# Embedding rows gathered with one field per partition, and ordered by ScalarE, in a compressed-interaction tower

**Profile.** How to read it: one execution, slowest core, us unless ns; L and a number is a source line. 1 busy time by engine, 2 the same in 40 slices (tenths; PEclk the granted TensorE clock), 3 DMA queues, 4 the chain that set the end, 5 groups by cost and what they waited for, 6 DMA issues and landing times.

```text
span 1168.7 us, 17419 instructions
## 1 busy us (share of the span) xinstructions
PE 1127.3 (96%) x6900; PEld 560.4 (48%) x6900; DVE 1105.9 (95%) x570; ACT 267.5 (23%) x461; POOL 946.0 (81%) x691
## 2 busy tenths in 40 slices
PE   1799999999999999999999999999999999999999
PEld 0233345363554546455463645536354453645546
DVE  0799999999999999999999999999999999999994
ACT  0012222222222221222222222222222222122221
POOL 6778888888888888888888888888888888885340
PEclk9999999999999999999999999999999999999999
DMA  3688656677665667755667765656766565775330
GB/s 104 213 277 271 188 173 203 211 239 247 202 212 147 216 217 247 247 169 176 198 212 238 247 220 154 200 192 228 247 200 222 149 215 210 247 247 165 115 73 1
DMA packets 106929, 231.99 MB, mean 199 GB/s; under 512 B 20096, under 2 KB 37776, under 8 KB 106848
## 3 DMA queue, kind: packets, MB, share of 16 engines
q1 hardware_dynamic: 53952, 160.70, 38.5%
q10 hardware_dynamic: 36512, 65.95, 19.7%
q0 software_dynamic: 16384, 4.23, 3.4%
HBM read 156.87 MB, written 8.40 MB: 141 GB/s over the span
## 4 chain that ended last, share of the span: by engine, by line
PE 86%; DVE 5%; POOL 4%; issue 3%; DMA 2%; SPq 1%; ACT 0%; DVEq 0%; POOLq 0%
PE acc L626 77%; DVE zv L428 5%; POOL emb L354 4%; PE top_ps L758 2%; PE acc L675 1%; PE top_ps L745 1%; PE top_ps L748 1%; PE top_ps L699 1%; PE top_ps L708 1%; DMA rot<-x_rows 1%; PE top_ps L766 1%; DMA emb<-tables,idx 0%; SPq L286 0%; SPq L306 0%; DMA x_rows<-x0t 0%
## 5 line engine op out<-in xcount | busy, mean ns | idle before, releaser
L428 DVE TENSOR_TENSOR zv<-x_ps,rot 128x2048 f32<-128x2048 f32 (+1 forms) x532 | 1088.0, 2114 | 22.3 <-DMA rot<-x_rows 8.3
L626 PE MATMUL acc<-zv,w_sb 128*64 128x512 f32 x3412 | 789.0, 593 | 7.8 <-DVE zv L428 7.1
L354 POOL DMA_INDIRECT emb<-tables,idx x512 | 488.3, 954 | 141.0 <-issue 135.1
L626 PEld LDWEIGHTS acc<-zv,w_sb 128*64 128x64 f32 x3412 | 318.9, 137 | 374.6 <-issue 248.7
L368 POOL TENSOR_TENSOR zp<-rot,x_rep 128x1024 f32<-128x1024 f32 x125 | 398.5, 3188 | 39.8 <-DMA x_rep<-x_sb 25.6
L486 ACT ACTIVATE x_ps<-x_rep 128x1024 f32<-128x1024 f32 x125 | 128.9, 1031 | 336.3 <-DMA x_rep<-x_sb 169.6
L626 PE MATMUL acc<-zp,w_sb 128*64 128x512 f32 x684 | 174.9, 592 | 0.0
L521 ACT ACTIVATE x_sb<-acc 128x256 f32<-128x256 f32 (+1 forms) x128 | 59.3, 490 | 343.8 <-PE acc L626 343.8
L626 PE MATMUL acc<-zv,w 128*64 128x256 f32 x1024 | 120.5, 388 | 3.6 <-DVE zv L428 3.6
L626 PEld LDWEIGHTS acc<-zp,w_sb 128*64 128x64 f32 x684 | 64.3, 137 | 82.4 <-issue 62.2
L626 PEld LDWEIGHTS acc<-zv,w 128*64 128x64 f32 x1024 | 71.3, 139 | 51.0 <-DVE zv L428 11.8
(11 more groups left out here) (49 smaller groups left out, 211.4 us busy)
## 6 DMA issues: line engine op xcount, KB each, us to landing
rot<-x_rows SPq DMA_DIRECT2D x256, 512.0 KB, 8.3
x_rep<-x_sb ACTq DMA_DIRECT2D x250, 256.0 KB
quad<-x_rows SPq DMA_DIRECT2D x30, 512.0 KB, 4.3
emb<-tables,idx POOLq DMA_INDIRECT x512
x_rows<-x0t SPq DMA_DIRECT2D x122, 64.0 KB
w_sb<-w SPq DMA_DIRECT2D x2, 512.0 KB
wt<-w_top SPq DMA_DIRECT2D x1, 512.0 KB
x_rows<-x0t ACTq DMA_DIRECT2D x6, 64.0 KB
```

Of the source, the lines that this page charges most:

```text
L354: nc.gpsimd.indirect_dma_start(emb[s % EMBS][:, i, :], None, tables, bass.IndirectOffsetOnAxis(ap=idx[:, s, i:i + 1], axis=0)).then_inc(ga ...
L428: nc.vector.tensor_tensor(out=zv[:, n % RING, 0:tiles, :], in0=bass.AP(x_ps[slot(unit)], 0, [[STEP, P], [0, tiles], [1, STEP]]), in1=rot[s ...
L626: ins = nc.tensor.matmul(acc[bank][HID * ab:HID * ab + HID, 0:width], weights, z[:, ab * BANK + n * width:ab * BANK + (n + 1) * width], st ...
```

**Starting point.**

| | us |
|---|---|
| time, median of 3 (lowest, highest) | 1170.98 (1169.63, 1171.32) |
| the profiled execution's own time | 1170.46 |
| its span in the trace | 1168.7 |
| TensorE (PE) busy | 1127.3 (96%) |
| VectorE (DVE) busy | 1105.9 (95%) |
| GpSimd (POOL) busy | 946.0 (81%) |
| ScalarE (ACT) busy | 267.5 (23%) |
| the 32 transposes, VectorE | 20.4 |
| the 32 squares, ScalarE | 13.3 |

**Reference program.**

```python
e = jnp.stack([tbl_f[ids[:, f]] for f in range(32)], axis=1)     # (2048, 32, 16)
x0 = xk = e
outs = []
for W in (W0, W1, W2):                                          # (32, 32 or 64, 64)
    xk = jax.nn.relu(jnp.einsum('bmd,bhd,mhk->bkd', x0, xk, W))
    outs.append(jnp.sum(xk, axis=2))
h = jnp.concatenate([jnp.concatenate(outs, axis=1), dense_ctx], axis=1)
h = jnp.maximum(h @ W_top1 + b_top1, 0.0)
h = jnp.maximum(h @ W_top2 + b_top2, 0.0)
y = h @ W_top3
```

**Change tried.** Each gather now takes one batch row of each of four groups for all 32 fields, so a partition holds only one field, of one group of 16 rows, and no transpose is needed: ScalarE copies the gathered tile into `x0t` in the order (half of the 16 values, value, row). Columns come in groups of 16 rows (four groups a step) where they came in groups of 32 (two). The call of the ordering stands in ScalarE's list directly ahead of that step's squares. The squares are taken twice, each time multiplied by a mask (`own`) that keeps every second group, so that TensorE's four square products of a step can take two groups at a time. The scratch is written by four DMAs a step as before, each now of 128 partitions x 128 values. The layouts of the indices, table offsets and square weights follow on the host.

```diff
-SQUARE = 32
-ROWS_HI = STEP_B // SQUARE
+ROWS_LO = 16
+ROWS_HI = STEP_B // ROWS_LO
 DHIGH = 2
 DLOW = DIM // DHIGH
-RUN = DLOW * SQUARE
+RUN = DLOW * ROWS_LO
+
+PAIRS = ROWS_HI // 2
...
-        x0t = [sb(f"x0t{n}", [P, RUN]) for n in range(X0TS)]
-        sq = [sb(f"sq{n}", [P, RUN]) for n in range(X0TS)]
+        x0t = [sb(f"x0t{n}", [P, DHIGH, RUN]) for n in range(X0TS)]
+
+        sq = [sb(f"sq{n}", [P, DHIGH, 2, RUN]) for n in range(X0TS)]
+        own = sb("own", [P, 2])
...
-            def write_scratch(s, his=range(ROWS_HI)):
+            def write_scratch(s, dim_halves=range(DHIGH)):
                 sp.wait_ge(x0t_ready, s + 1)
-                for hi in his:
+                for dh in dim_halves:
                     for dup in range(DUP // FIELDS):
-                        sp.dma_start(x0_rows(s, dup * FIELDS, hi * RUN, [[BANK, FIELDS * DHIGH], [1, RUN]]),
-                                     x0t[s % X0TS][hi * P // ROWS_HI:(hi + 1) * P // ROWS_HI, :]
-                                     ).then_inc(scratch_written[s % X0TS], 16)
+                        sp.dma_start(x0_rows(s, dup * FIELDS, dh * BANK, [[RUN, ROWS_HI], [STEP, FIELDS], [1, RUN]]),
+                                     x0t[s % X0TS][:, dh, :]).then_inc(scratch_written[s % X0TS], 16)
...
-            def transpose(s):
-
-                dve.wait_ge(gathered[s % EMBS], 16 * GATHERS * (s // EMBS + 1))
-                if s >= X0TS:
-                    dve.wait_ge(scratch_written[s % X0TS], rows_written(s - X0TS))
-                    dve.wait_ge(sq_ready, s - X0TS + 1)
-                nc.vector.transpose(out=x0t[s % X0TS][:, :].rearrange("p (d b) -> p d b", d=DLOW),
-                                    in_=emb[s % EMBS][:, :, :].rearrange("p f (h d) -> p d (f h)", h=DHIGH)
-                                    ).then_inc(x0t_ready, 1)
-
+            for n in range(ROWS_HI):
+                nc.vector.memset(own[n * FIELDS:(n + 1) * FIELDS, n % 2:n % 2 + 1], 1.0)
+                ins = nc.vector.memset(own[n * FIELDS:(n + 1) * FIELDS, 1 - n % 2:2 - n % 2], 0.0)
+            ins.then_inc(own_ready, 1)
...
-            transpose(0)
             for (layer, s, g), first, end in PIECES:
                 for i in range(first, end):
                     product(layer, s, g, i)
-                    if (layer, s, g, i) == (1, 0, 0, 1):
-                        transpose(1)
-                    if (layer, s, g, i) == (1, 0, 1, 3):
-                        transpose(2)
-                    if (layer, g) == (2, 0) and i == (2 if s == 0 else 1) and s + 3 < STEPS:
-                        transpose(s + 3)
...
+            def order(s):
+
+                act.wait_ge(gathered[s % EMBS], 16 * GATHERS * (s // EMBS + 1))
+                if s >= X0TS:
+                    act.wait_ge(scratch_written[s % X0TS], rows_written(s - X0TS))
+                    act.wait_ge(sq_ready, s - X0TS + 1)
+                nc.scalar.activation(x0t[s % X0TS][:, :, :].rearrange("p h (d b) -> p h d b", d=DLOW),
+                                     emb[s % EMBS][:, :, :].rearrange("p b (h d) -> p h d b", h=DHIGH), ACT.Copy
+                                     ).then_inc(x0t_ready, 1)
+
             def squares(s):
 
                 act.wait_ge(x0t_ready, s + 1)
-                nc.scalar.activation(sq[s % X0TS][:, :], x0t[s % X0TS][:, :], ACT.Square).then_inc(sq_ready, 1)
+                for lo in range(2):
+                    ins = nc.scalar.activation(sq[s % X0TS][:, :, lo, :], x0t[s % X0TS][:, :, :], ACT.Square,
+                                               scale=own[:, lo:lo + 1])
+                ins.then_inc(sq_ready, 1)
...
             ins.then_inc(pick_ready, 1)
+            act.wait_ge(own_ready, 1)
+            order(0)
             write_scratch(0, [1])
             squares(0)
...
                 if (layer, s, g) == (1, 0, 0):
-                    write_scratch(1, range(ROWS_HI))
+                    order(1)
+                    write_scratch(1, range(DHIGH))
                     squares(1)
...
                 if (layer, s, g) == (1, 1, 0):
+                    order(2)
                     squares(2)
                 if layer == 2 and g == 0 and s + 3 < STEPS:
+                    order(s + 3)
                     squares(s + 3)
...
                 unit = UNIT[0, s, 0]
                 pe.wait_ge(x0t_ready, s + 1)
-                for hi in range(ROWS_HI):
-
-                    if hi > 0:
+                for pair in range(PAIRS):
+
+                    if pair > 0:
                         pe.wait_ge(half_selected, s + 1)
+                    rows = slice(pair * P // PAIRS, (pair + 1) * P // PAIRS)
                     for dh in range(DHIGH):
-                        rows = hi * P // ROWS_HI
-                        column = dh * BANK + hi * RUN
-                        ins = nc.tensor.matmul(x_ps[slot(unit)][:, column:column + RUN],
-                                               pick[rows:rows + FIELDS * DHIGH, dh, :],
-                                               x0t[s % X0TS][rows:rows + FIELDS * DHIGH, :], start=True, stop=True)
-                    ins.then_inc(half_selected if hi == 0 else x_selected, 1)
+                        for lo in range(2):
+                            column = dh * BANK + (2 * pair + lo) * RUN
+                            ins = nc.tensor.matmul(x_ps[slot(unit)][:, column:column + RUN], pick[rows, lo, :],
+                                                   x0t[s % X0TS][rows, dh, :], start=True, stop=True)
+                    ins.then_inc(half_selected if pair == 0 else x_selected, 1)
...
             def square_tile(s):
 
                 pe.wait_ge(sq_ready, s + 1)
-                for hi in range(ROWS_HI):
-                    rows = slice(hi * P // ROWS_HI, (hi + 1) * P // ROWS_HI)
+                for pair in range(PAIRS):
+                    rows = slice(pair * P // PAIRS, (pair + 1) * P // PAIRS)
                     for ab in range(2):
-                        nc.tensor.matmul(acc[banks(0, s)[hi]][HID * ab:HID * ab + HID, 0:RUN],
-                                         w0_sq[rows, ab, :], sq[s % X0TS][rows, :], start=True, stop=False)
+                        nc.tensor.matmul(acc[banks(0, s)[pair]][HID * ab:HID * ab + HID, 0:2 * RUN],
+                                         w0_sq[rows, :], sq[s % X0TS][rows, ab, :, :], start=True, stop=False)
...
             def block_columns(layer, c, d):
 
-                return xsum[layer][:, :, d * SQUARE:(d + 1) * SQUARE]
+                return xsum[layer][:, :, d * ROWS_LO:(d + 1) * ROWS_LO]
...
-    by_step = plain("ids").reshape(STEPS, ROWS_HI, SQUARE, FIELDS // GATHERS, GATHERS)
-    arrays["ids"] = np.ascontiguousarray(by_step.transpose(1, 3, 2, 0, 4).reshape(P, STEPS * GATHERS))
+    by_step = plain("ids").reshape(STEPS, ROWS_HI, ROWS_LO, FIELDS)
+    arrays["ids"] = np.ascontiguousarray(by_step.transpose(1, 3, 0, 2).reshape(P, STEPS * GATHERS))
...
-    squares = np.zeros((ROWS_HI, FIELDS, DHIGH, DHIGH, HID), np.float32)
-    for half in range(DHIGH):
-        squares[:, :, half, half, :] = W0[np.arange(FIELDS), np.arange(FIELDS)]
-    arrays["w0d"] = squares.reshape(P, DHIGH, HID)
+    arrays["w0d"] = np.ascontiguousarray(np.tile(W0[np.arange(FIELDS), np.arange(FIELDS)], (ROWS_HI, 1)))
```

More of the change, by code:

```diff
@@ L194, in build @@
         w0_mirror = sb("w0_mirror", [P, T0, HID])
-        w0_sq = sb("w0_sq", [P, DHIGH, HID])
+        w0_sq = sb("w0_sq", [P, HID])
         wk = [sb("w1_sb", [P, HALVES * ROT, HID]), sb("w2_sb", [P, HALVES * ROT, HID])]
@@ L232, in build @@
         w_in, w0_ready = sem("w_in"), sem("w0_ready")
-        fold_ready, pick_ready = sem("fold_ready"), sem("pick_ready")
+        fold_ready, own_ready, pick_ready = sem("fold_ready"), sem("own_ready"), sem("pick_ready")
         idx_in, base_in, rows_ready = sem("idx_in"), sem("base_in"), sem("rows_ready")
@@ L313, in _ @@
             sp.dma_start(idx[:, 1:STEPS, :], ids[:, GATHERS:STEPS * GATHERS]).then_inc(idx_in, 16)
-            for dst, src in ((w0[:, :, :], w0a), (w0_mirror[:, :, :], w0b), (w0_sq[:, :, :], w0d), (wk[0][:, :, :], w1),
+            for dst, src in ((w0[:, :, :], w0a), (w0_mirror[:, :, :], w0b), (w0_sq[:, :], w0d), (wk[0][:, :, :], w1),
                              (wk[1][:, :, :], w2), (wt1[:, 0, :], w_top1[0:P, :]),
@@ L486, in fill, with write_scratch @@
                 nc.scalar.activation(x_ps[slot(unit)][:, :], src, ACT.Copy).then_inc(x_ps_ready, 1)
-            def write_scratch(s, his):
+            def write_scratch(s, dim_halves):
                 act.wait_ge(x0t_ready, s + 1)
-                for hi in his:
+                for dh in dim_halves:
                     for dup in range(DUP // FIELDS):
-                        act.dma_start(x0_rows(s, dup * FIELDS, hi * RUN, [[BANK, FIELDS * DHIGH], [1, RUN]]),
-                                      x0t[s % X0TS][hi * P // ROWS_HI:(hi + 1) * P // ROWS_HI, :]
-                                      ).then_inc(scratch_written[s % X0TS], 16)
```

(23 more changed lines are left out.)

**Forecast.** TensorE was taken to set the pace from about 162 us on. In the start, +5.8 us at VectorE less at most 1.9 us given back made net +4 us: 1175 us predicted, range 1171.5 to 1184.

**Outcome.** Run time went up by 0.76%.

The changed kernel took 1179.40 us (median of 5, 1177.66 to 1182.56) against 1170.98 us: 0.76% slower, ratio 1.0076, 95% interval 1.0064 to 1.0088. The profiled execution took 1177.66 us and has a span of 1175.8 us, 7.1 us more than before. The predicted direction and range held; the predicted size, +4 us, was half of the 8.4 us that came.

What follows compares the result with a forecast made beforehand.

Steps and rivals of the forecast that it cites:

- +5.8 us at VectorE: In the start, step 2's later ordering makes VectorE resume near 92.9 us instead of 87.1.
- That TensorE bounds the run from 162 us on: From about 162 us TensorE is full, so saving VectorE one 0.64 us transpose a step buys nothing.
- That ScalarE's place in the list makes step 2 late: In the start, ordering behind fill and evacuation has step 2's tile ready near 73.3 us instead of 67.50.
- The write, "2.35 us, so rather more": Step 2's rows written to memory in the start: 2.35 us before, rather more in 512-byte pieces.
- The loads behind the write: Step 2's rotated tiles, loaded after the write in the start, were taken to need 10.25 us.
- case for no loss: Step 2's later loads land several microseconds sooner than 10.25 us, saved transposes (up to 2.5 us) show: about 1170 us.
- Give-back of 1.9 us from three transposes: Transposes no longer made at 96, 127 and 162 us give back at most 3 x 0.64 = 1.9 us.
- That the steady part might add stalls: Steady ordering slips from 609.43 to about 615.96 us; a few stalls may add some microseconds, mostly hidden.

**Why the direction was right and the size was not.**

**The main cause.** The changed kernel is 8.4 us slower because step 2 (the third of the 32 steps of 64 rows) is ordered late, in the first 100 us, and because the slower write of its rows to memory stands behind that. ScalarE reaches the ordering only behind a fill and an evacuation, at 74.94 us, where VectorE had transposed at 66.84; the fourth rotated tile of step 2, which VectorE's second product of the step needs, then lands at 95.26 us instead of 87.1, VectorE and TensorE stand still, and TensorE, which has no spare time afterwards, carries the delay to the end. With the ordering of step 2 alone moved ahead of the fill, the changed kernel took 1171.0 us, as much as the one before (ratio 1.0004, 0.9995 to 1.0014). With the transpose of step 2 alone made late in the kernel before, that kernel took 1175.9 us, and with the ordering left late but the writes cut so that their outermost dimension is 32 fields, the changed kernel took 1173.4. So the late place by itself is worth 3 to 5 us, and the slower write makes it 8.4.

Five kernels, us from the start of the span (the last row but one is the pass of TensorE that shows the delay carried on):

| | before | changed | ordering moved ahead | writes respread | before, transpose late |
|---|---|---|---|---|---|
| step 2 ordered | 67.50 | 75.59 | 69.75 | 74.57 | 74.42 |
| its writes landed, next load issued | 72.84 | 84.44 | 75.97 | 79.04 | 80.56 |
| its fourth rotated tile landed | 87.1 | 95.26 | 87.9 | 91.12 | 91.77 |
| VectorE's product on it starts | 87.15 | 95.34 | 87.97 | 91.20 | 91.85 |
| TensorE's pass | 280.22 | 287.35 | 280.00 | 283.21 | 284.92 |
| time | 1170.98 | 1179.40 | 1171.00 | 1173.42 | 1175.90 |

The prediction had +5.8 us at VectorE and 1.9 us of it given back by saved transposes. At VectorE it was +8.2: the ordering 8.1 us late, the write 3.5 us longer, the loads behind it 3.4 us shorter.

**That TensorE bounds the run from 162 us on, so that 32 transposes of 0.64 us buy nothing there: right.** It is busy for 300.00 of 300.00 us from 600 to 900 us in both kernels, and repeats its two steps every 69.26 us in both.

**That ScalarE's place in the list makes step 2 late: right, and sized short.** The prediction had the tile ordered at 73.3 us; it was 75.59. The ordering took 0.64 us instead of 0.5, and the fill ahead of it started at 73.50 instead of 71.96, where it had been expected 0.6 us earlier than that. A part of this comes from step 0: its writes, too, were slower (the first load of rotated tiles went out at 30.47 us instead of 28.89), so that VectorE was later and not earlier in spite of the transposes saved. It does not account for all: with the ordering moved ahead that load went out at 30.92, and the fill still started at 72.66. Where the other 0.8 us comes from is open.

**The write, "2.35 us, so rather more": the term of the sum that was mis-sized.** The prediction kept the write's old length in its sum and expected some more from the smaller pieces. The write went to 5.96 us, and from ordered tile to next load it went from 5.34 to 8.85 us. The cause is not the 512-byte piece: with pieces of 512 bytes and 32 fields outermost the writes landed in 2.25 us, with 4 groups outermost in 5.96, with 2 in 8.48. The pattern is not all of it: the same write with 4 groups outermost took 4.35 us with the ordering moved ahead and 3.72 at step 0 of the changed kernel, and the old write took 3.32 with the transpose late. In the slower case of each, loads of the other layer's input were issued in the middle of the write; that they slow it was not isolated. While the changed kernel's writes of step 0 were under way, the DMA engines were busy for two to four tenths and moved some 50 to 100 GB/s, where the kernel before kept them at seven and eight tenths with over 200. That few of the DMA engines carry such a write is inferred from this; how many work on it is in no row. The Trainium skill, "DMA: Bandwidth & Descriptors", section "Why a DMA increments its semaphore by 16 and not by 1", says that the engines a transfer uses are the largest number up to 16 that divides the size of the slowest dimension of both patterns. By that rule the three writes have 16, 4 and 2 engines, and the order of the measured times agrees; they grow less than in proportion.

**The loads behind the write: sized too long.** The prediction kept 10.25 us for the rotated tile and put a faster landing into its case for no loss. That landing was faster: from the issue of the first load behind the write to the landing of the fourth rotated tile it took 10.8 us instead of 14.2. That gave 3.4 us back, nearly what the slower write had taken. That the two nearly cancel is luck, since the sum had neither of them. With the writes respread it took 4.47 us from the ordering's end to the next load's issue, and the loads took 12.1.

**Give-back of 1.9 us from three transposes: about half came.** VectorE resumed 8.2 us late (95.34 for 87.15), TensorE's later pass was 7.13 us late, so 1.1 us came back; in the other two kernels of the table that make no transposes it was 1.0 and 1.1. In the kernel before with the transpose late, which saves none, nothing came back (4.7 us late at both).

**The step that was missing: the clock.** The sum had no term for it. While TensorE waited (0.38 us of work at 90 to 95 us) its granted clock fell, to 0.75 in the 5 us behind. The profiled execution had a mean clock of 0.999 and was 7.2 us slower than the profiled one before; the other four had 0.996 and 0.997 and took 1178.29 to 1182.56 us. In all ten executions with the ordering moved ahead the mean clock was 1.000 and the time stayed at 1170.06 to 1172.18. So the last 1.2 us of the median (8.4 for the 7.2 of the profiled pair) go with a lower clock; where in those four executions it fell is in no trace, and that the clock alone costs them was not tried by itself.

**That the steady part might add stalls: it did not.** The ordering is later there as well (622.64 us where the transpose had started at 609.43, 6 us beyond the shift of the whole run), but TensorE's pass is 7.13 us late at 287 us and the span is 7.1 us longer.

**What fell on the way.** After the result, the late place and the slow write were thought to add up to the loss. They do not add: removing the first leaves nothing (1171.0 us), removing the second leaves 1173.4 us. They are in one chain that is lost only as far as it ends behind VectorE's own arrival (87.67 us with the ordering moved ahead), and the second has a cost only when the first has used up the room. With both removed the kernel took 1171.7 us.

**What stays open.** With the ordering as a copy on VectorE, at the places of the transposes, step 2 was ordered by 69.13 us and its fourth tile still landed only at 92.78; that kernel took 1188.86 us, most of the loss coming later, where VectorE's copies were held up beside GpSimd's work. Its writes were issued at 69.16 us and the loads of the other layer at 69.33, and those loads were waited for until 76.14 us (72.66 with the ordering moved ahead on ScalarE). That they hindered each other is read from this trace and was not isolated.

**What to carry to other kernels.**

Work that is taken off a busy engine lands in another engine's list of work, and what counts is what it then stands behind: here a 0.64 us operation waited behind a fill and an evacuation, and of its 32 turns the one that met a hungry pipeline, step 2's, cost all that was lost. Look for the stretches, mostly at the start, where the bottleneck is not yet saturated, and compare each new operation's place there with the time at which its inputs are ready. When a layout changes, look at the outermost dimension of each DMA that follows it, and not only at the size of its pieces; and expect two delays in one chain to be hidden or shown together, not to add.

**What the runs showed of the hardware.**

The write of 256 KB a step in four DMAs from SBUF landed 2.35, 5.96 and 8.48 us after its last issue with 64, 4 and 2 as outermost dimension in memory (pieces of 1 KB in the first, of 512 bytes in the others). Other cases of the same patterns took 3.32 us (64), 3.72, 4.35 and 6.09 us (4) and 7.18 us (2).

VectorE's copy of 128x256 float32 values (0.39 us median) took up to 4.38 us where GpSimd was at work, and ended 0.25 us behind GpSimd's sum and product. Another, at 168.04 us, took 3.12 us and ended at 171.16, where GpSimd's sum had begun at 167.32 and its product ended at 170.92. The transposes of as many values took 0.63 to 0.65 us in all 32 cases; the one at 609.43 stood beside a GpSimd product from 609.37 to 611.77. The Trainium skill, "SBUF — State Buffer", section "Who interferes with whom", says that copies may use the port pair shared with GpSimd, and that the one that comes second is blocked until the other is done. The copy at 168.04 agrees, with the wait running over two GpSimd instructions in a row. The longest agrees in part: its record starts at 657.14, ahead of GpSimd's sum at 657.70, and it still ended last.

A standstill of TensorE of 5.33 us (it had been busy for 4.28 of the 5 us up to 90 us) was followed by a stretch at a granted clock of 0.75. In the kernel with the late transpose, TensorE was busy for 1.99 of 5 us, and 0.55 and then 0.77 followed, each over 5 us.
